# Two-layer cross-attention with routed experts: steps written out, alternating row buffers, routing sums one step later

## The diff under test

All steps are written out instead of looping over some of them. Two more row buffers `tb_more` lie in space that the expert weights use later; tiles 0 and 1 of even groups before the last two use them. `ranks` and `place` of group t-1 move from the end of step t-1 (counted as the code counts, t) into the next step, behind `values(1)`, on a second bank; the last two steps still run theirs at the end. The scatters of tiles 2 and 3 come behind the second norm of tile 0, those of tiles 0 and 1 later. The first norm of the next group's fourth tile comes ahead of the second norms on GpSimd and ScalarE. In step NS-1 the load of the expert weights, and ScalarE's first conversions of them, wait for the two extra buffers.

```diff
-BANK_OF_RANKS = 1
+BANK_OF_RANKS = [1, 2]
...
+        tb_more = raw_8192[:, 2 * kbd_cols:2 * kbd_cols + 2 * ROW].rearrange("p (j n) -> p j n", j=2)
...
+        def slot_of(t, j):
+            return j + ST if j < 2 and t % 2 == 0 and t < NS - 1 else j
+        def rows_of(t, j):
+            i = slot_of(t, j)
+            return tb_more[:, i - ST, :] if i >= ST else tb[:, i, :]
+        def freed(i, t, l):
+            uses = [sum(slot_of(s, j) == i for s in range(1, end) for j in range(ST)) for end in (t, NS + 1)]
+            return 16 * (l + 1) + 32 * (uses[0] + uses[1] * l)
...
-        def pipeline(eng, step, segments=SEGMENTS):
-            for a, b, row in segments:
-                if b - a == 1:
-                    step(a, row, **has(a))
-                else:
-                    with eng.Fori(a, b) as t:
-                        step(t, row, **has(None))
+        def pipeline(step, end=NS + 1):
+            for t in range(-1, end):
+                step(t, min(max(t, 0) // SB, BATCH - 1), **has(t))
...   SyncE, step NS-1
                         sp.wait_ge(S["sc_ready"], TILES * (l + 1))
+                        for i in (ST, ST + 1):
+                            sp.wait_ge(tb_free[i], freed(i, NS + 1, l))
                         for e in range(4):
                             load_up(e)
...   TensorE
                         wait_bank(pe, ("O", j), t, l)
+                        if 2 <= t < NS and BANK["O", j] == BANK_OF_RANKS[1]:
+                            pe.wait_ge(S["rank_done"], t + (NS + 1) * l)
...
-                    def ranks():
+                    def ranks(s):
-                        pe.wait_ge(S["hot_ready"], t + NS * l)
-                        wait_bank(pe, "ranks", t, l)
+                        pe.wait_ge(S["hot_ready"], s + NS * l)
+                        if s < t:
+                            pe.wait_ge(*unit_read(("V", 4 + BANK_OF_RANKS[1]), t, l))
+                        else:
+                            wait_bank(pe, "ranks", t, l)
...
                         if o and j == 0:
                             values(1)
+                            if 2 <= t < NS:
+                                ranks(t - 1)
                         if o:
                             project_out(j)
...
-                    if o:
-                        ranks()
+                    if t >= NS - 1:
+                        ranks(t)
...   ScalarE
                     for j in range(ST):
+                        if x and not start and j == 1:
+                            norm(t + 1, 3)
                         if o and j >= 1:
                             norm2(j - 1)
...
-                        elif x and j == 1:
-                            norm(t + 1, 3)
...
+                            if t == NS - 1 and j == 1:
+                                for i in (ST, ST + 1):
+                                    act.wait_ge(tb_free[i], freed(i, NS + 1, l))
...   VectorE
-                        wait_apart(dve, tb_free[j], 16 * (l + 1) + 32 * (t - 1 + NS * l))
-                        dve.tensor_tensor(tb[:, j, 0:D], pW[BANK["O", j]][:, :], x_res[:, i, :], ALU.add
+                        dve.wait_ge(tb_free[slot_of(t, j)], freed(slot_of(t, j), t, l))
+                        dve.tensor_tensor(rows_of(t, j)[:, 0:D], pW[BANK["O", j]][:, :], x_res[:, i, :], ALU.add
...
                         if o and j == 0:
                             values(1)
+                            if 2 <= t < NS:
+                                place(t - 1)
...
-                    if o:
-                        place()
+                    if t >= NS - 1:
+                        place(t)
...   GpSimd
-                    if before:
-                        scatter(0)
                     if o:
                         add_bias(0)
-                    if before:
-                        scatter(1)
+                    if x:
+                        norm(t + 1, 3)
+                    if o:
+                        add_bias(1)
                     for j in range(ST):
                         if o:
                             norm2(j)
-                        if x and j == 0:
-                            norm(t + 1, 3)
-                        if o and j < ST - 1:
+                        if before and j == 0:
+                            scatter(2)
+                            scatter(3)
+                        if o and 1 <= j < ST - 1:
                             add_bias(j + 1)
-                        if before and j < 2:
-                            scatter(j + 2)
+                        if before and 1 <= j < 3:
+                            scatter(j - 1)
```

More of the change, by code:

```diff
@@ L272, in build @@
         mask_loaded = [sem(f"mask_loaded{i}") for i in range(2)]
-        tb_free = [sem(f"tb_free{i}") for i in range(ST)]
+        tb_free = [sem(f"tb_free{i}") for i in range(ST + 2)]
         up_loaded = [sem(f"up_loaded{i}") for i in range(E)]
@@ L282, in f32 @@
             return ap.bitcast(F32)
-        SEGMENTS = [(-1, 0, 0), (0, 1, 0), (1, SB, 0), (SB, SB + 1, 1), (SB + 1, NS - 2, 1), (NS - 2, NS - 1, 1), (NS - 1, NS, 1), (NS, NS + 1, 1)]
-        POOL_SEGMENTS = ([(-1, 0, 0), (0, 1, 0), (1, 2, 0), (2, SB, 0)] + SEGMENTS[3:] + [(NS + 1, NS + 2, 1)])
+        def slot_of(t, j):
[6 more added lines that the diff above has]
+            return 16 * (l + 1) + 32 * (uses[0] + uses[1] * l)
         def has(t):
@@ L346, in wait_bank @@
             static = isinstance(t, int)
-            n, back = UNITS.index(unit) if unit in UNITS else len(UNITS) + BANK_OF_RANKS, 0
+            n, back = UNITS.index(unit) if unit in UNITS else len(UNITS) + BANK_OF_RANKS[0], 0
             while True:
@@ L525, in load_down @@
                     sp.dma_start(piece(l, "down", e)[2], io[f"L{l}_down"][e]).then_inc(dn_loaded[e], 16)
-                pipeline(sp, step)
+                pipeline(step)
             def experts(l):
@@ L531, in experts @@
                 sp.wait_ge(S["rows_ready"], 3 * l + 1)
-                for i in range(ST):
-                    sp.wait_ge(tb_free[i], 16 * (l + 1) + 32 * (NS * (l + 1) - 1))
+                for i in range(ST + 2):
+                    sp.wait_ge(tb_free[i], freed(i, NS, l))
                 def row(j):
@@ L548, in load_tokens @@
                             for i in range(ST):
-                                sp.wait_ge(tb_free[i], 16 * (l + 1) + 32 * NS * (l + 1))
+                                sp.wait_ge(tb_free[i], freed(i, NS + 1, l))
                         if isinstance(j, int) and j == PHASE:
@@ L590, in _ @@
             for i in range(ST):
-                sp.wait_ge(tb_free[i], 16 * LAYERS + 32 * NS * LAYERS)
+                sp.wait_ge(tb_free[i], freed(i, NS + 1, LAYERS - 1))
         @block.tensor
@@ L688, in router @@
                         for k in range(KD):
-                            mm = pe.transpose(bank[:, k * P:(k + 1) * P], tb[:, j, ROW - D + k * P:ROW - D + (k + 1) * P], ident[:, :])
+                            mm = pe.transpose(bank[:, k * P:(k + 1) * P], rows_of(t, j)[:, ROW - D + k * P:ROW - D + (k + 1) * P], ident[:, :])
                         mm.then_inc(S["rt_ready"], 1)
@@ L733, in values @@
                             wait_bank(pe, unit, t, l)
-                            if h == 1 and BANK[unit] == BANK_OF_RANKS:
+                            if t == NS and BANK[unit] == BANK_OF_RANKS[0]:
                                 pe.wait_ge(S["rank_done"], t + (NS + 1) * l)
@@ L742, in values @@
                             mm.then_inc(S["ov_ready"], 1)
-                    def ranks():
-                        pe.wait_ge(S["hot_ready"], t + NS * l)
-                        wait_bank(pe, "ranks", t, l)
-                        pfx = pW[BANK_OF_RANKS][:, 0:(ST + 1) * 2 * E]
+                    def ranks(s):
[4 more added lines that the diff above has]
+                            wait_bank(pe, "ranks", t, l)
+                        pfx = pW[BANK_OF_RANKS[s < t]][:, 0:(ST + 1) * 2 * E]
                         pe.matmul(pfx[:, 0:ST * 2 * E], upper[:, :], hot[:, :, :, :].rearrange("p j k e -> p (j k e)"), start=True,
@@ L795, in step @@
                             tokens(t + 2, j)
-                    if o:
-                        ranks()
-                pipeline(pe, step)
+                    if t >= NS - 1:
+                        ranks(t)
+                pipeline(step)
             def experts(l):
@@ L1003, in norm2 @@
                         act.wait_ge(S["shift2_ready"], n + 1)
-                        act.activation(tb[:, j, ROW - D:ROW], tb[:, j, 0:D], ACT.Identity, bias=shift2[:, i:i + 1],
+                        act.activation(rows_of(t, j)[:, ROW - D:ROW], rows_of(t, j)[:, 0:D], ACT.Identity, bias=shift2[:, i:i + 1],
                                        scale=rstd2[:, i:i + 1]).then_inc(S["xn2_ready"], 1)
@@ L1087, in step @@
                         high(l, 3)
-                pipeline(act, step)
+                pipeline(step)
             def high(l, i):
```

(54 more changed lines are left out.)

## The computation

```python
x = x + attn0(layernorm(x), ctx)          # 16 heads of 32, softmax over 77 keys, output projection
x = x + moe0(layernorm(x))                # logits -> top 2 -> softmax of the two -> gelu expert, weighted sum
x = x + attn1(layernorm(x), ctx, mask)    # the mask is zero
x = x + moe1(layernorm(x))                # top 2 of 8, silu(u) * v experts, weighted sum
```

## Baseline

| | before |
|---|---|
| median of 3 runs | 1621.68 us (1616.34 to 1623.94) |
| profiled execution: its own time, its span | 1637.2 us, 1635.4 us |
| TensorE matmul busy | 1424.2 us, 87% of the span |
| VectorE busy | 1124.2 us, 69% |
| ScalarE busy | 753.2 us, 46% |
| GpSimd busy | 669.6 us, 41% |
| chain that ended last, by engine | PE 52%, DVE 18%, issue 8%, DMA 7%, POOL 7%, ACT 6% |
| of it, landing of the second-slot scatter | 5% |

### One profiled run, no edit

How to read it: one execution, slowest core, us unless ns; L and a number is a source line. 1 busy time by engine, 2 the same in 40 slices (tenths; PEclk the granted TensorE clock), 3 DMA queues, 4 the chain that set the end, 5 groups by cost and what they waited for, 6 DMA issues and landing times.

```text
span 1635.4 us, 33990 instructions
## 1 busy us (share of the span) xinstructions
PE 1424.2 (87%) x9648; PEld 1248.2 (76%) x9649; DVE 1124.2 (69%) x2340; ACT 753.2 (46%) x1780; POOL 669.6 (41%) x834
## 2 busy tenths in 40 slices
PE   7699998988987699999977898898998975999896
PEld 5588777877776599999955787787787864898785
DVE  5877887777776665555557777778778665776565
ACT  3344544544433433333335676476567453333332
POOL 2333663564364422222232246346346335333233
PEclk9699999999988799999986999999999977999998
DMA  5121332232174577867641112223313236787885
GB/s 167 47 79 52 124 135 91 98 124 90 73 276 145 190 226 246 246 208 215 201 139 31 42 42 106 81 79 106 100 64 109 82 142 213 249 282 229 251 246 169
DMA packets 106024, 236.95 MB, mean 145 GB/s; under 512 B 20493, under 2 KB 20621, under 8 KB 105264
## 3 DMA queue, kind: packets, MB, share of 16 engines
q1 hardware_dynamic: 78832, 150.67, 30.6%
q0 software_dynamic: 27072, 84.77, 13.6%
HBM read 150.70 MB, written 100.56 MB: 154 GB/s over the span
## 4 chain that ended last, share of the span: by engine, by line
PE 52%; DVE 18%; issue 8%; DMA 7%; POOL 7%; ACT 6%; DVEq 1%; SPq 0%; POOLq 0%; ACTq 0%
PE pA L837 13%; PE pW L862 9%; PE pW L709 8%; PE pW L740 7%; DMA second_slots<-plain,slot_u 5%; PE pA L723 4%; PE pA L824 4%; DVE split L1305 2%; ACT plain L938 2%; PE pW L668 2%; POOL rstd L1707 2%; DVE den L1264 2%; POOL first_slots L1746 2%; DVE less_mx L1254 2%; DVE plain L1277 1%
## 5 line engine op out<-in xcount | busy, mean ns | idle before, releaser
L837 PEld LDWEIGHTS pA<-split 128*128 128x128 f32 x1872 | 245.7, 193 | 46.3 <-issue 36.9
L837 PE MATMUL pA<-split 128*128 x1872 | 257.4, 288 | 22.5 <-DVE split L1569 19.2
L668 PE MATMUL pW<-split 128*128 128x512 f32 x768 | 199.1, 410 | 10.2 <-DVE split L1315 10.2
L1569 DVE TENSOR_TENSOR split<-pA,split 128x512 fp32r<-128x512 f32 x156 | 107.6, 691 | 142.8 <-ACT split L1115 142.5
L709 PE MATMUL pW<-split 128*128 128x512 f32 x768 | 203.9, 417 | 1.4 <-DVE split L1289 1.4
L862 PE MATMUL pW<-split 128*128 x702 | 200.6, 412 | 1.2 <-DVE split L1583 1.0
L668 PEld LDWEIGHTS pW<-split 128*128 128x128 f32 x768 | 144.9, 195 | 44.4 <-DVE split L1315 11.8
L1705 POOL TENSOR_SCALAR veps<-mv 128x1 f32<-128x1 f32 x128 | 31.0, 242 | 360.5 <-DVE mv L1233 291.9
L1737 POOL TENSOR_TENSOR plain<-plain,rden 128x1232 f32<-128x1232 f32 x64 | 144.2, 2254 | 79.2 <-DVE rden L1269 78.9
L709 PEld LDWEIGHTS pW<-split 128*128 128x128 f32 x768 | 149.3, 201 | 32.9 <-DVE split L1289 1.8
L740 PE MATMUL pW<-split 103*128 103x256 f32 (+1 forms) x1152 | 163.7, 307 | 6.2 <-DVE split L1305 6.2
(11 more groups left out here) (164 smaller groups left out, 2455.6 us busy)
## 6 DMA issues: line engine op xcount, KB each, us to landing
plain<-first_slots SPq DMA_DIRECT2D x78, 264.0 KB
plain<-half_results SPq DMA_DIRECT2D x78, 260.0 KB
plain<-first_slots SPq DMA_DIRECT2D x78, 256.0 KB, 3.5
plain<-second_slots SPq DMA_DIRECT2D x78, 256.0 KB, 3.4
plain<-x SPq DMA_DIRECT2D x62, 256.0 KB, 3.0
plain<-x_after_layer SPq DMA_DIRECT2D x62, 256.0 KB, 2.9
raw<-L_up SPq DMA_DIRECT2D x16, 512.0 KB, 7.6
first_slots<-x SPq DMA_DIRECT2D x8, 520.0 KB, 5.6
```

The costliest lines, as they stand in the source:

```text
L668: mm = pe.matmul(bank[:, :], oT[a][:, k, j * P:(j + 1) * P], wo[b][:, k, :], start=(k == 0 and i == 0), stop=(k == KD - 1 and i == 2))
L837: mm = pe.matmul(bank, xgT[u % 2][a][:, k, :], w_up[l][b][:, bass.ds(e * (KD * HID) + k * HID, HID)], start=(k == 0 and i == 0), stop=(k = ...
L1569: dve.tensor_tensor(xgT[u % 2][1], pA[:, u % 2, :].rearrange("p (k n) -> p k n", k=KD), f32(xgT[u % 2][0]), ALU.subtract).then_inc(S["xg_l ...
```

## Expected

TensorE was taken as nearly setting the pace, 53.15 us of a 59 us step. Savings of 4.1 us less 1.1 us over 12 steps gave 36 us, 34 kept for later expert-weight loading: 1588 us, range 1562 to 1612.

## Measured

Slower: a run takes 1.6% more time than it did.

| | before | after |
|---|---|---|
| median, runs of one comparison | 1622.81 us (1616.34 to 1631.23, 4 runs) | 1651.38 us (1650.84 to 1652.11, 4 runs) |
| ratio of after to before | | 1.0157, 95% interval 1.0127 to 1.0187 |
| profiled execution, its span | 1635.4 us | 1649.1 us |
| chain that ended last: POOL, DVE, DMA | 7%, 18%, 7% | 15%, 12%, 3% |

The change made the kernel 1.6% slower, 28.6 us by the medians; 34 us faster had been forecast. The profiled execution of before (1637.2 us) lies above all four timed runs, so the two traces show only 13.7 us of the difference; the size of the outcome is therefore taken from the timed runs, and the traces show where the time goes.

The account below looks back on a forecast made before the run.

Parts of the forecast that it names:

- Three waits go: VectorE's 3.29 us for tile 0's old scatter, TensorE's 2.87 us for the fourth norm and its routing-comparison wait would vanish.
- 2.9 us a step for the fourth norm: TensorE's wait for the next group's fourth norm, queued on GpSimd behind tile 0's second norm, would be saved each step.
- 1.2 us for the comparison: At the step's end, TensorE's wait for the top-two comparison before the routing sums would be saved: 1.2 us a step.
- The sums in mid-step cost 1.1 us a step: Moved routing sums would wait for the third value split before project_out(0) may start, adding an estimated 1.1 us.
- The sum, 3 us for each of 12 steps, or 36 us: TensorE's net saving: 4.1 us a step less 1.1 us, in steps t = 2 to 7 of both layers; 34 us kept.
- two operations earlier: Tile 2's scatter is placed two operations earlier on GpSimd, so its late landing was held unlikely.
- The way to the other side: Tile 2's scatter, without second buffer, starts after the placing, exposing 8.5 us: 66 us lost, 1688 us; held unlikely.
- Written-out steps save next to nothing: Writing out all steps instead of looping would save next to nothing, since most were single already.

## Afterwards

### Why the prediction was wrong

Forecast were 1588 us, 34 us faster; measured were 1651.38 us, 28.6 us slower than before.

**The main cause.** The change issues all four scatters of a step on GpSimd between the second norm of tile 0 and that of tile 3; before, two of them stood at the head of the step. Each tile's scatter holds GpSimd for 2.54 us and so holds up the second norms that stand behind it. ScalarE, and TensorE behind it, wait for those norms: TensorE 62.5 + 4.7 = 67.2 us over the span, where it had been 26.2 us. With the scatters of tiles 0 and 1 moved to the end of the step, and nothing else changed, the kernel took 1604.08 us, 47 us less, and this wait was 35.1 + 5.2 = 40.3 us. With additions of 2.5 us on GpSimd in the two emptied places it took 1653.45 us again. So the rest of the change gains 22 us (1604.08 against 1626.25 us of the kernel before in the same comparison), and the two scatters in mid-step cost 47 us: 25 us slower by this sum, 28.6 us by the direct comparison.

The step that was read is one of the first layer, 315 to 377 us in the changed kernel's trace. Counted from the first matmul of the second half of the values there, tile 3's second norm starts on GpSimd at 33.30 us before, at 33.10 us after, and at 29.51 us with the two scatters moved: by then the scatters have used up what the other parts of the change had won. From there to the next group's values it takes 10.30, 12.32 and 10.29 us.

**Point by point.**

- *Three waits go: VectorE's for the old scatter's landing, TensorE's for the next group's fourth norm, TensorE's for the routing comparison.* Right that they go: over the span the first fell from 29.8 to 9.9 us and the third from 19.6 to 7.9 us, and in the step that was read VectorE's 3.29 us ahead of tile 0's residual and TensorE's 2.87 us for the fourth norm vanished.
- *Their size, 2.9 us a step for the fourth norm and 1.2 us for the comparison.* The 2.9 us were one step's. Over the span TensorE's wait for the first norms, the fourth among them, fell from 42.9 to 24.2 us, 1.6 us for each of 12 steps, and that for the comparison by 11.7 us, 1.0 us a step.
- *The sums in mid-step cost 1.1 us a step.* Too much: ahead of the moved sums TensorE waited 1.7 us in all, 10 times at most 0.2 us, for the value split.
- *The sum, 3 us for each of 12 steps, or 36 us.* Too large even without the new cost: with the two scatters out of the way the kernel gained 22 us on the kernel before (ratio 0.9866, 0.9813 to 0.9920), 1.8 us a step. The buffers, the earlier norm and the written-out steps without the moved sums, all scatters in their old places, gave 1621.75 us, 0.2% less than before (0.9953 to 1.0000): there tile 0's second norm stood on GpSimd behind tile 1's scatter, and TensorE's waits for the second norms rose from 26.2 to 41.5 us.
- *The step that failed.* The sum had no term for GpSimd's time, and it measured 47 us. The prediction looked at the place of tile 2's scatter on GpSimd only for when its transfer lands, and found it "two operations earlier". It didn't ask what stands behind the scatters in that queue. GpSimd's 41% of the span hid that it has hardly a gap in mid-step: in the changed kernel it was busy 8.8 of the 10 us from 356 to 366 us, and with the two scatters gone it still had only 0.56 + 1.23 = 1.79 us of waiting ahead of the norms of tiles 2 and 3, against 5.1 us of two scatters.
- *The way to the other side, tile 2's scatter landing too late and 66 us more than before.* The time did end on that side, but not by that way: VectorE's waits for landings are only 9.9 us in all.
- *Written-out steps save next to nothing.* Right: the kernel before with written-out steps alone took 1630.02 us, ratio 1.0018 (0.9992 to 1.0045).

**Why 47 us, when the norm came only 3.6 us later.** In the step that was read, the stretch from the first matmul of the second half of the values to that of the next group's first half is 45.42 us in the changed kernel and 39.80 us with two scatters moved, 5.6 us apart (47 us over the 10 steps in which the scatters move are 4.7 us), though the norms of tiles 1 and 3 are only 14.88 - 11.30 = 3.6 us further apart. The rest goes with TensorE's clock. The timeline of the changed kernel, TensorE:

```profile
359.06 0.65 PE L699 MATMUL pW<-ident,plain 128*128 128x128 f32 x4 [1.53 <-ACT plain L1019]
...
366.50 0.66 PE L699 MATMUL pW<-ident,plain 128*128 128x128 f32 x4 [1.93 <-ACT plain L1019]
368.99 2.86 PE L733 MATMUL pA<-ident,plain 128*103 128x128 f32 x12 [1.84 <-DVE split L1323]
371.50 4.46 PE L719 MATMUL pW<-split 128*128 128x512 f32 x12
```

and with the two scatters moved, the same pieces:

```profile
352.81 0.64 PE L699 MATMUL pW<-ident,plain 128*128 128x128 f32 x4
354.24 1.53 PE L733 MATMUL pA<-ident,plain 128*103 128x128 f32 x12 [0.79 <-DVE split L1323]
355.52 3.02 PE L719 MATMUL pW<-split 128*128 128x512 f32 x12
```

After waits of 1.53, 1.93 and 1.84 us the twelve transposes took 2.86 us in place of 1.53 us, and the twelve query matmuls 4.46 us in place of 3.02 us, 2.8 us more for the same work. The granted clock, as a share of the full 2.4 GHz, stands in the rows by stretch (the number ahead of the last two), first of the changed kernel, then with two scatters moved:

```profile
366.50:376.60 10.10, 8.26 (x36) 7.14 (x37) 7.22 (x17) 4.71 (x10) 4.60 (x5) 0.66 0.00 0
```

```profile
351.50:359.80 8.30, 7.04 (x47) 6.10 (x46) 7.25 (x18) 5.47 (x13) 5.08 (x5) 1.00 0.00 0
```

0.66 is a mean over time at 1.2 and at 2.4 GHz, and 1.00 is 2.4 GHz throughout. The Trainium skill, "TensorE: Matmul & The Clock Gate", section "HAM oscillation — how this bites in real kernels", describes a matmul kernel whose waits for DMA between groups of matmuls let the clock fall, so that the next group starts slow. This trace agrees, though the waits are for other engines: behind the last of the three the transposes took 2.86 us against 1.53 us.

Over the whole span the two traces are 46.9 us apart. By the profile the same 9648 matmuls are busy 1432.6 us in the changed kernel and 1414.2 us with two scatters moved, 18.4 us of it; the other 28.5 us are idle time of TensorE, of which its waits for the second norms make 67.2 - 40.3 = 26.9 us. The clock is no loss of the change alone: the kernel before has 0.66 from 344 to 354 us of its step, behind the 2.87 us wait for the fourth norm, and its matmuls are busy 1424.2 us.

A GpSimd row for a scatter says how long the engine is held, not how long the data take. The scatter issued at 345.82 us took 0.97 us of GpSimd, and VectorE's residual waited for its landing until 352.82 us. The Trainium skill, "Perfetto Trace Analysis", section "DMA Instruction — SWDGE (GPSIMD)", states that such an interval ends with the writing of the descriptors and not with the data; the trace agrees, by these 7 us. The prediction had counted the time to the landing and left out GpSimd's.

### What to carry to other kernels

Where a change moves work on an engine that isn't busy over the span, list that engine's queue in the stretch and ask which instruction behind the moved one is waited for; it is the gaps of that stretch that count, not the share of the span. The transfers whose buffers were doubled here needed no early place in the issuing queue: at the end of the step, behind the work that others wait for, they cost 47 us less. Work of the same length that nothing reads, put in the emptied place, tells the engine's time from the transfer's.

### What was not expected of the hardware

The cost of GpSimd's time was far from even: with two scatters of a step moved to its end, in 10 steps, the kernel took 1604.08 us; additions of 1.8 us on GpSimd in each of the two places where they had stood brought 1625.77 us, 21.7 us more, and additions of 2.5 us in place of 1.8 us brought 1653.45 us, another 27.7 us for 0.7 us more in each of the 20 places. In the step that was read the mean granted clock from values to values was 1.00 without additions, 0.96 with 1.8 us, and 0.92 with 2.5 us, as in the changed kernel. Rows by stretch without additions, with two, and with three:

```profile
320.02:359.82 39.80, 36.01 (x267) 31.15 (x265) 34.92 (x70) 18.69 (x33) 25.21 (x33) 1.00 0.26 87
```

```profile
326.85:369.66 42.81, 37.84 (x268) 32.60 (x266) 34.86 (x69) 18.11 (x31) 28.51 (x37) 0.96 0.24 81
```

```profile
332.46:377.91 45.45, 38.70 (x267) 33.53 (x266) 34.98 (x69) 18.13 (x31) 29.92 (x39) 0.92 0.24 76
```

The same matmuls are busy for 36.01, 37.84 and 38.70 us: a wait cost its own length and the slower matmuls behind it. But the clock is not what makes the last 0.7 us so dear: over the span the matmuls are busy 11.7 us longer with two additions than with none, and only 6.9 us longer again with three. The shorter additions in part filled time in which GpSimd had waited: 3.6 us of them in a step put tile 3's second norm 2.0 us further behind tile 1's (13.31 us in place of 11.30 us), and the next 1.5 us put it 1.6 us further (14.91 us). Whether that is the whole of the unevenness was not tried.
